# Expert weights preloaded and copied on chip in a table-driven mixture-of-experts kernel

### What does this kernel compute?

```python
h = tok_ref(x, ...)                                  # embedding of a token, D = 128
h = h + attn_ref(layernorm(h), W_qkv, ...)           # softmax((q - k) * SCALE) * v, then W_proj
# h + ffn(layernorm(h)):
logits = xt @ Ws + bs                                # E = 8 experts
probs = softmax(logits); prob_max = max(probs)
onehot = one_hot(argmax(probs))
y = vmap(lambda w1, b1, w2, b2: gelu(xt @ w1 + b1) @ w2 + b2)(W1, b1, W2, b2)   # F = 512
out = einsum('te,etd->td', onehot, y) * prob_max[:, None]
```

### What was edited?

All eight `w1` blocks are loaded at the start into `w1_sb` in one transfer, and the SyncE loads inside the steps are gone. VectorE copies the block of each of steps 1 to 11 into `w1_now` (`stage`); steps 0 and 12 have a fixed expert and tile and read `w1_sb` directly. On TensorE `up(0)` stands within the second part of the sort, `up(1)` before the third, and so on. `logits` and `best` lie in PSUM, and the tables for ties are full size, so `onehot` and `less` take one instruction each instead of two. The largest probability (`lsum`, `pmax`) is computed after the early sort matrices. GpSimd splits the first five table tiles, VectorE only the last. The first round of look-ups has 512 tokens per tile instead of 1,024, and `acc` starts with steps 0 and 1 at b = 5. The core of the diff:

```diff
-FIRST_TOKENS = 2 * MM_BANK * P
+FIRST_TOKENS = MM_BANK * P
...
-    WEIGHED = {5: (0, 3), 6: (3, 6), 7: (6, 8)}
+    WEIGHED = {5: (0, 2), 6: (2, 5), 7: (5, 8)}
     WEIGHED.update((b, (b, b + 1)) for b in range(8, STEPS - 1))
+    STAGED = {0: (4, 5), 2: (6, 7, 8), 3: (9, 10, 11)}
...
-        w1_now = sb("w1_now", [P, STEPS, F + FC])
+        w1_sb = sb("w1_sb", [P, E, F + FC])
+        w1_now = sb("w1_now", [P, STEPS - 2, F + FC])
+        w1_step = [w1_sb[:, 0, :]] + [w1_now[:, k, :] for k in range(STEPS - 2)] + [w1_sb[:, E - 1, :]]
...
+        logits = ps[:, 0, 256:256 + TILES * E].rearrange("p (t e) -> p t e", e=E)
+        best = ps[:, 0, 320:320 + TILES * (E + 1)].rearrange("p (t e) -> p t e", e=E + 1)
...
-            sp.dma_start(w1_now[:, 0, :], w1[:, 0, :]).then_inc(w1_in[0], 16)
+            sp.dma_start(w1_sb[:, :, :], w1[:, :, :]).then_inc(w1_in, 16)
             sp.dma_start(w2_sb[:, :, :, :], w2[:, :, :, :]).then_inc(w2_in, 16)
-            sp.dma_start(w1_now[:, STEPS - 1, :], w1[:, E - 1, :]).then_inc(w1_in[STEPS - 1], 16)
...
-            sp.wait_ge(steps_done, 1)
-            for k in range(1, STEPS - 1):
-                e = sp.value_load(step_expert[0:1, k:k + 1], min_val=max(0, k - TILES + 1), max_val=min(k, E - 1))
-                sp.dma_start(w1_now[:, k, :], w1[:, bass.ds(e, 1), :].rearrange("p a n -> p (a n)")
-                             ).then_inc(w1_in[k], 16)
-                if k == 2:
-                    sp.wait_ge(source_cast, 1)
-                    sp.dma_start(row_places.rearrange("(p t) n -> p (t n)", p=P),
-                                 source_int[:, :, 0]).then_inc(places_out, 16)
+            sp.wait_ge(source_cast, 1)
+            sp.dma_start(row_places.rearrange("(p t) n -> p (t n)", p=P),
+                         source_int[:, :, 0]).then_inc(places_out, 16)
...
+            for t in range(TILES - 1):
+                pool.wait_ge(tab_done, t + 1)
+                pool.tensor_tensor(tab_rest[:, t, :], acc_rows[:, t, :], acc_high[:, t, :], ALU.subtract
+                                   ).then_inc(rest_done, 1)
+                pool.wait_ge(rest_done, t + 1)
+                pool.tensor_tensor(tab_low[:, t, :], tab_rest[:, t, :], tab_mid[:, t, :], ALU.subtract
+                                   ).then_inc(low_done, 1)
+                pool.wait_ge(low_done, t + 1)
...
             xT_copy(1)
             gelu(0)
+            gelu(1)
             xT_copy(2)
-            gelu(1)
+            gelu(2)
             xT_copy(3)
-            for b in range(2, STEPS):
+            for b in range(3, STEPS):
                 gelu(b)
                 if b == 7:
                     act.wait_ge(acc_in, 16)
...
                         ins = act.activation(last_id[k * QUARTER:k * QUARTER + LAST, :], row_id[0:LAST, TILES - 1, :],
                                              ACT.Copy)
                     ins.then_inc(last_ids, 1)
-            high(TILES - 1)
-            mid(TILES - 1)
+            last_high_and_mid()
...
-            SORTED = (1, 3, 3, 4)
+                experts[b] = pe.value_load(step_expert[0:1, b:b + 1], min_val=max(0, b - TILES + 1),
+                                           max_val=min(b, E - 1))
+
+            def one(b, number):
+                return slice(number, number + 1) if b in (0, STEPS - 1) else bass.ds(number, 1)
+
+            SORTED = (1, 2, 3, 3, 4)
 
             def up(b):
-                pe.wait_ge(w1_in[b], 16)
+                if b in (0, STEPS - 1):
+                    pe.wait_ge(w1_in, 16)
+                else:
+                    pe.wait_ge(w1_staged, b)
                 if b < len(SORTED):
                     pe.wait_ge(xT_done, SORTED[b])
                 if b >= 2:
                     pe.wait_ge(gelu_done, FC * (b - 1))
-                tile = b - experts[b]
                 for c in range(FC):
-                    mm = pe.matmul(ps_hid[b % 2][:, c, :], w1_now[:, b, c * P:(c + 1) * P],
-                                   xT[:, bass.ds(tile, 1), :], start=True, stop=True)
+                    mm = pe.matmul(ps_hid[b % 2][:, c, :], w1_step[b][:, c * P:(c + 1) * P],
+                                   xT[:, one(b, b - experts[b]), :], start=True, stop=True)
                 mm.then_inc(up_done, 1)
...
             keep_warm(4)
             sort(0)
-            sort(1)
+            sort(1, 0, 2)
+            up(0)
+            sort(1, 2)
+            pe.wait_ge(steps_done, 1)
+            expert(1)
+            up(1)
+            sort(2)
             pe.wait_ge(w2_in, 16)
-            pe.wait_ge(steps_done, 1)
-            expert(0)
-            expert(1)
-            up(0)
-            sort(2)
-            up(1)
             down(0)
+            expert(2)
+            up(2)
+            down(1)
             sort(3)
-            for b in range(2, STEPS):
-                expert(b)
+            for b in range(3, STEPS):
+                if b < STEPS - 1:
+                    expert(b)
                 up(b)
                 down(b - 1)
-            picking((0, 1), 0, True)
+            picking((0,), 0, True)
             down(STEPS - 1)
             for t in range(1, TILES):
-                picking((0, 1), t, True)
-            for c in range(2, MM_BANKS):
+                picking((0,), t, True)
+            for c in range(1, MM_BANKS):
                 for t in range(TILES):
                     picking((c,), t, False)
...
-            dve.wait_ge(lexp_done, 1)
-            then(dve.tensor_reduce(lsum[:, :, :], lexp[:, :, :], AX.X, ALU.add))
-            dve.reciprocal(pmax[:, :, :], lsum[:, :, :]).then_inc(pmax_done, 1)
...
+            dve.wait_ge(lexp_done, 1)
+            then(dve.tensor_reduce(lsum[:, :, :], lexp[:, :, :], AX.X, ALU.add))
+            dve.reciprocal(pmax[:, :, :], lsum[:, :, :]).then_inc(pmax_done, 1)
+            dve.wait_ge(steps_done, 1)
+            dve.wait_ge(w1_in, 16)
+
+            def stage(k):
+                dve.tensor_copy(w1_step[k], w1_sb[:, bass.ds(experts[k], 1), :].rearrange("p a n -> p (a n)")
+                                ).then_inc(w1_staged, 1)
+
+            experts = {0: 0, 1: expert(1)}
+            stage(1)
             for t in SORT_ORDER:
                 sort_picking(t, SORT_EARLY, ROWS)
+            for k in (2, 3):
+                experts[k] = expert(k)
+                stage(k)
...
             for b in range(STEPS - 1):
-                if b + 3 < STEPS:
-                    experts.append(expert(b + 3))
                 add_bias(b)
+                for k in STAGED.get(b, ()):
+                    experts[k] = expert(k)
+                    stage(k)
                 if b == 1:
                     clip_tokens()
                 if b == 5:
                     step_weights()
                 for k in range(*WEIGHED.get(b, (0, 0))):
+                    if 8 <= b < 6 + TILES:
+                        picking(b - 6, 0, FIRST_TOKENS)
                     weigh_step(k)
-                if b >= 8:
-                    rest_and_low(b - 8)
-                if 6 <= b < 6 + TILES:
-                    picking(b - 6, 0, FIRST_TOKENS)
-            rest_and_low(TILES - 2)
+                    if 6 <= b <= 7 and k == WEIGHED[b][0]:
+                        picking(b - 6, 0, FIRST_TOKENS)
             t, b = TILES - 1, STEPS - 1
...
-            rest_and_low(t)
+            rest_and_low_of_last()
```

More of the change, by code:

```diff
@@ L139, in build @@
         neg_half = sb("neg_half", [P, 2])
-        tie_rank = sb("tie_rank", [P, E])
+        tie_rank = sb("tie_rank", [P, TILES, E])
+        tie_less = sb("tie_less", [P, TILES, E])
         row_no = sb("row_no", [P, TILES])
@@ L235, in build @@
         PICK_BANKS = (0, 1, 6, 7, 2)
-        phases_in, vel_loaded, scale_in, con_in, emb_in, w_in, rw_in, w2_in, b2_in, tok_loaded, mm_loaded = (
+        phases_in, vel_loaded, scale_in, con_in, emb_in, w_in, rw_in, w1_in, w2_in, b2_in, tok_loaded, mm_loaded = (
             sem(n) for n in ("phases_in", "vel_loaded", "scale_in", "con_in", "emb_in", "w_in", "rw_in",
-                             "w2_in", "b2_in", "tok_loaded", "mm_loaded"))
-        w1_in = [sem(f"w1_in{k}") for k in range(STEPS)]
+                             "w1_in", "w2_in", "b2_in", "tok_loaded", "mm_loaded"))
+        w1_staged = sem("w1_staged")
         zeros_set = sem("zeros_set")
         consts_set = sem("consts_set")
+        ties_set = sem("ties_set")
         cols_scaled = sem("cols_scaled")
@@ L318, in build @@
         low_done = sem("low_done")
+        last_rest_done = sem("last_rest_done")
+        last_low_done = sem("last_low_done")
         table_out = sem("table_out")
@@ L384, in _ @@
             pool.memset(ones_bf[:, :], 1.0)
-            pool.memset(onehot[:, TILES - 1, :], 0.0)
-            pool.memset(less[:, TILES - 1, :], 0.0)
-            pool.iota(tie_rank[:, :], [[-1, E]], base=E, channel_multiplier=0, allow_small_or_imprecise_dtypes=True)
+            pool.memset(tie_rank[:, TILES - 1, :], 0.0)
```

(73 more changed lines are left out.)

25 lines of the change are left out of this document (9 added, 16 removed).

### Where does the old version spend its time?

How to read it: one execution, slowest core, us unless ns; L and a number is a source line. 1 busy time by engine, 2 the same in 40 slices (tenths; PEclk the granted TensorE clock), 3 DMA queues, 4 the chain that set the end, 5 groups by cost and what they waited for, 6 DMA issues and landing times.

```text
span 88.8 us, 2176 instructions
## 1 busy us (share of the span) xinstructions
PE 73.9 (83%) x709; PEld 61.8 (70%) x711; DVE 49.1 (55%) x171; ACT 35.3 (40%) x101; POOL 46.8 (53%) x73
## 2 busy tenths in 40 slices
PE   4999975687899179669999999989999999999300
PEld 1484533354686037649999999979999999999200
DVE  1388899867999999500062245677889950000000
ACT  3893561113153471254377569754502040220200
POOL 7307441710078868787788777840000377777730
PEclk9999999965999999999999999999999999999995
DMA  1767999940000000797996800001010017475562
GB/s 33 182 214 281 316 419 410 381 171 0 4 7 0 0 0 0 186 182 203 328 294 193 269 13 8 4 1 59 30 37 30 7 42 268 147 235 161 166 195 100
DMA packets 7315, 12.38 MB, mean 139 GB/s; under 512 B 1640, under 2 KB 3884, under 8 KB 7048
## 3 DMA queue, kind: packets, MB, share of 16 engines
q1 hardware_dynamic: 5498, 9.71, 33.4%
q0 software_dynamic: 1008, 1.14, 5.3%
q10 hardware_dynamic: 798, 1.38, 4.1%
HBM read 9.39 MB, written 2.84 MB: 138 GB/s over the span
## 4 chain that ended last, share of the span: by engine, by line
PE 37%; DVE 26%; POOL 14%; issue 10%; ACT 3%; DVEq 2%; DMA 2%; POOLq 1%
POOL attention L473 12%; PE ps L758 8%; PE ps L767 6%; PE ps L608 6%; PE ps L738 5%; DVE acc L1086 5%; PE ps L617 3%; DVE attention L867 2%; PE ps L660 2%; PE ps L643 2%; DVE pick L1108 2%; DVE y L1074 2%; POOL rstd L411 2%; DMA table_rows<-acc 2%; POOLq L101 1%
## 5 line engine op out<-in xcount | busy, mean ns | idle before, releaser
L473 POOL DMA_INDIRECT attention<-table_rows,tok_place x12 | 11.4, 949 | 14.7 <-DMA table_rows<-acc 11.3
L565 ACT ACTIVATE act_hid<-ps,w_now 128x128 f32<-128x128 f32 x52 | 14.9, 369 | 10.5 <-PE ps L758 10.5
L758 PE MATMUL ps<-xT,w_now 128*128 (+1 forms) x104 | 14.1, 279 | 1.8 <-ACT xT L558 1.5
L465 POOL DMA_INDIRECT tok_place<-row_places,tok x12 | 12.6, 1052 | 3.7 <-issue 3.7
L758 PEld LDWEIGHTS ps<-xT,w_now 128*128 128x128 f32 x104 | 12.6, 192 | 2.4 <-issue 2.4
L767 PE MATMUL ps<-w_sb,act_hid 128*128 (+1 forms) x104 | 13.9, 276 | 0.0
L767 PEld LDWEIGHTS ps<-w_sb,act_hid 128*128 128x128 f32 x104 | 12.6, 192 | 0.1
L608 PE MATMUL ps<-zeros 128*128 128x512 bf16 x29 | 10.5, 474 | 1.2 <-DVE zeros L842 1.2
L1074 DVE TENSOR_TENSOR y<-ps,b_sb 128x128 f32<-128x128 f32 x12 | 3.5, 290 | 13.2 <-PE ps L767 11.8
L410 POOL TENSOR_SCALAR ve<-mv 128x2 f32<-128x2 f32 (+1 forms) x7 | 1.8, 264 | 15.4 <-DVE mv L862 14.2
L785 PE MATMUL ps<-acc,pick 128*128 128x128 bf16 x100 | 9.1, 220 | 0.0
(11 more groups left out here) (155 smaller groups left out, 125.4 us busy)
## 6 DMA issues: line engine op xcount, KB each, us to landing
w_now<-w SPq DMA_DIRECT2D x13, 258.0 KB, 4.4
w_sb<-w SPq DMA_DIRECT2D x1, 2048.0 KB, 13.1
mm_in<-x_mm SPq DMA_DIRECT2D x1, 1280.0 KB, 8.1
out<-attention ACTq DMA_DIRECT2D x5, 256.0 KB
b_sb<-b SPq DMA_DIRECT2D x1, 512.0 KB, 13.8
out<-attention SPq DMA_DIRECT2D x2, 256.0 KB
acc<-rows_by_expert SPq DMA_DIRECT2D x1, 390.0 KB, 4.5
table_rows<-acc SPq DMA_DIRECT2D x5, 64.0 KB, 1.5
```

The source lines that it names most:

```text
L465: pool.indirect_dma_start(out=tok_place[:, j:j + 1], out_offset=None, in_=row_places.ap()[:, :], in_offset=bass.IndirectOffsetOnAxis(ap=to ...
L473: pool.indirect_dma_start(out=got[:, j, :], out_offset=None, in_=table_rows.ap()[:, :], in_offset=bass.IndirectOffsetOnAxis(ap=tok_place[: ...
L565: act.activation(act_hid[:, b % 2, c, :], ps_hid[b % 2][:, c, :], ACT.Gelu, bias=w1_now[:, b, F + c:F + c + 1]).then_inc(gelu_done, 1)
L758: mm = pe.matmul(ps_hid[b % 2][:, c, :], w1_now[:, b, c * P:(c + 1) * P], xT[:, bass.ds(tile, 1), :], start=True, stop=True)
```

### How fast was the old version?

| what | us |
|---|---|
| median of three runs | 89.88 |
| the profiled execution: its own time, its span | 90.59, 88.8 |
| TensorE (PE) busy | 73.9 (83%) |
| VectorE (DVE) busy | 49.1 (55%) |
| ScalarE (ACT) busy | 35.3 (40%) |
| GpSimd (POOL) busy | 46.8 (53%) |
| DVE idle before L1074, ended by PE L767 | 11.8 |
| GpSimd idle before L473, ended by the DMA `table_rows<-acc` | 11.3 |
| last `pick` matmuls of the look-up on TensorE start | 82.54 |
| SyncE issues the load of `acc` | 47.7 |

### What did the forecast say?

GpSimd's gathers, waiting for the last update of acc, were taken to bound the kernel, TensorE's end close behind. That update comes 1.3 + 0.8 + 0.7 = 2.8 us sooner, plus perhaps 0.4: 3.2 us, so 86.7 us, range 85.4 to 88.6.

### What happened to the run time?

New time over old: 0.959, so faster.

The changed kernel takes 86.08 us (median of four runs, 85.91 to 86.45), the kernel before 89.69 us on the same chip (89.45 to 90.52): a ratio of 0.959, 95% interval 0.952 to 0.966. The span of the profiled execution falls from 88.8 to 84.4 us. One thing must be known to read the two spans: in the profiled execution of before, the granted TensorE clock was 0.59 and 0.56 from 18 to 22 us (about its 1.2 GHz level), in that of after it was 1.00 there. That fall is worth 1.07 of the 4.4 us: the third addition of the projection's result (VectorE, `wide_rows`) starts at 25.72 us before and 24.04 us after, and at 24.65 us in a kernel with the old front and no fall (the first experiment). The medians hold little of it: of seven runs of before on the chip of the first experiments six lie between 89.3 and 89.5 us.

A forecast was written before the change was run, and what follows sets the result against it.

The forecast's parts named there:

- GpSimd's gathers move with it: After the last table tile: GpSimd's chain of gathers was to move with the last update of acc, 3.2 us sooner.
- VectorE's lag behind the last `down`: Late expert steps: VectorE, nearly 1.8 us behind TensorE, was to follow within 0.5 us, making the last acc 1.3 sooner.
- TensorE's picks ahead of it: TensorE before the last down: only half the picks of tile 0 stand there, 0.7 us less.
- the new order of the first steps: TensorE's first steps: the two waits for xT, 0.67 and 0.80 us, partly filled, about 0.8 us won.
- the gate chain: Gate stages: a shorter chain was to bring the last acc perhaps 0.4 us sooner.
- The copies: VectorE: eleven added copies of 516 columns, about 0.4 us each, 4.5 us in all, mostly in idle time before L1074.
- the load of `acc` came sooner: No longer behind the w1 loads, it lets weighing start sooner; part of over 3 us off VectorE's backlog.
- TensorE's own end: TensorE's last picks and output: end moves only by about 1.2 us, which should still fit under GpSimd's chain.

The follow-up runs named there:

- the first experiment: The changed kernel with logits and best in SBUF, onehot and less in two instructions each, and GpSimd's first residual early again: 87.56 us, ratio 0.980.

### Why was the prediction right?

**The time was right, the sum was right by terms that cancel.** Forecast was that the last update of `acc` comes 3.2 us sooner, that GpSimd's gathers move with it, and so 86.7 us; measured were 3.6 us by the medians and 86.08 us. In the traces the last update came 5.96 us sooner, 4.89 us without the fall of the clock in the profile of before, and 1.03 us of that was lost again before the first gather. The forecast's terms against the traces: VectorE's lag behind the last `down` 1.3 us (measured 1.66), TensorE's picks ahead of it 0.7 (0.68), the new order of the first steps 0.8 (0.40 up to the fourth `up`, and not by the order), the gate chain 0.4 (1.78 for all that lies ahead of the sort). TensorE's shorter waits in the steps behind the fourth `up` (0.37) and the loss of 1.03 us had no term. That the too small gain and the missing loss largely cancelled was luck.

**The main cause: VectorE no longer lags behind TensorE at the end of the expert steps.** The prediction said so: the table's last update sets when GpSimd may gather, and it is late because VectorE does splits, picks and weighing in the late steps. With the end of the steps changed (splits on GpSimd, a first round of 512 tokens, weighing rescheduled, VectorE's register loads done early), w1 loaded by SyncE, the old order and the old front, the kernel took 86.26 us against 89.42 us typical of before; by the traces 0.85 of these 3.2 us came from the later largest probability and the fixed first step, which it kept. Put the other way, with splits, picks, weighing and register loads put back into the changed kernel it took 89.29 us. The time from the start of the last `down` to the last update fell from 2.87 to 1.21 us (forecast 1.3 less, measured 1.7 less), and TensorE's picks ahead of the last `down` from 1.36 to 0.68 us (forecast 0.7).

**What the prediction left out of that cause: the register loads.** Before, VectorE loads an expert number into a register in each of the first ten steps, and it can stand in its way. The chain of waits of the kernel before, at the update of step 2's result and the next bias:

```profile
54.72 0.32 DVE acc L1086
55.04 0.03 issue
55.08 0.20 DVEq L1053
55.28 0.04 issue
55.32 0.02 DVEq L1053
55.34 0.05 issue
55.39 0.07 DVEq L1074
55.46 0.05 issue
55.51 0.30 DVE y L1074
```

From 55.04 to 55.51 us no operation runs, with 0.22 us in the load's line (L1053). In the two steps behind it a pick runs meanwhile, and the line has at most 0.04 us of the chain. The change does these loads beside the copies, in the first steps.

The kernel's time alone shows too little of the two parts: putting back the splits, picks and weighing cost 0.55 us, the loads 0.48 us (with the end changed and w1 on SyncE), both together 3.2 us. Part of the difference is that the last write of the table took 1.39 instead of 2.39 us once the splits were back on VectorE. The time from the start of the ninth `up` to the last update, which holds neither the front nor the table write, shows more. It is 10.92 us after; with splits, picks and weighing put back it is 1.78 us more, and the loads add 0.52 us (11.39 against 10.87 us). In the kernel of before, which has both, it is 3.10 us more (14.02 us), and with both put back into the changed kernel 14.43 us. So the first part has the larger effect, and the two together cost some 0.8 us more than their sum. VectorE waits 0.55 to 0.83 us in each late step of the changed kernel, which hides much of one of them; with both, TensorE waits too. In the kernel with both put back, the doubled loads cost another 0.86 us ahead of the ninth `up`, a part of its 3.2 us that the kernel of before doesn't have.

**The gate chain was sized at 0.4 us; what lies ahead of the sort gave 1.8.** Of it 0.61 us had no term: the change also holds back GpSimd's first residual until VectorE's second norm is done, so that the third addition of the projection's result comes 0.61 us sooner. 0.33 us are the largest probability moved behind the sort matrices, and 0.84 us the gate chain itself. With `logits` and `best` in SBUF, `onehot` and `less` in two instructions each and the first residual early, as before, the changed kernel took 87.56 instead of 86.08 us, 1.48 us more. Two things are at work. One is company: two norms of VectorE take 1.36 us beside a GpSimd residual and 0.60 us without it, and two 48-column operations 0.42 and 0.65 us beside GpSimd's splits and 0.22 and 0.21 us once their operand lies in PSUM. The other is fewer instructions: `onehot` and `less` take 0.67 us in four and 0.24 us in two. The Trainium skill, page "SBUF — State Buffer", section "Who interferes with whom", says that VectorE and GpSimd share one pair of SBUF ports, held for a whole instruction, by VectorE for its fast copies and `tensor_scalar` and, against a GpSimd operation that reads SBUF, for any with two SBUF inputs; the rows of the norms and of the 48-column operations agree. That is also the likely reason why the update of `acc` took 0.55 instead of 0.35 us beside the moved splits, which cost nothing since VectorE was waiting. Company moves on with the schedule: the two norms behind `less` took 0.59 us with the old front, 0.89 us in the profile of the change and 1.25 us in six other kernels with the same front, so the gate chain's 0.84 us may be 0.5 in another execution.

**The new order of the first steps was sized at 0.8 us and gave nothing that these runs show.** The wait of 0.67 us before `up(0)` is gone in a kernel with the old order as well, in which the first step is fixed; so it wasn't the order that won it but most likely the fixed step, the one edit at this place. (The profile of before puts this wait down to a copy of sorted rows that `up(0)` doesn't need.) The wait before `up(1)` is 0.68 us in the new order and 0.79 us in the old. From VectorE's first sort matrix to the fourth `up` it was 12.41 us before, 12.01 us after, and 11.89 and 11.90 us with the old order and w1 on SyncE, with the new front and with the old. With the order alone put back the kernel took 87.06 us on a chip where the intervals can't tell it from the change.

**The copies were priced at 0.4 us each, and as if hidden.** They take 0.43 us (the conversion of 2,560 columns in 1.48 us, from which the price was said to come, gives 0.30 by width), but each has a register load ahead of it, so one follows the other every 0.75 us; three of them fill more than a step of 1.79 us, the bias of step 4 is late, and TensorE loses 0.35 us before the ninth `up`. With w1 loaded by SyncE inside the steps and the old order the kernel took 84.79 us, 1.29 us faster than the change: the part after which the change is named loses time. Of the 1.29 us, 0.66 lie between the last update and the first gather (3.54 against 2.88 us). That the load of `acc` came sooner bought nothing, against the prediction.

**A loss was not foreseen.** The last write of the table took 2.39 instead of 1.39 us, which took back 1.0 us. It took 2.35 to 2.46 us in the three kernels with both preloaded w1 and splits on GpSimd, 1.7 to 2.0 us in the four with the splits on GpSimd and w1 on SyncE, and 1.38 to 1.56 us in the three with preloaded w1 and splits on VectorE. So both have a part. With the splits on GpSimd the last write also follows the one before it after some 1.0 instead of 1.7 to 2.1 us; which of these makes it slow was not tested.

The steps from kernel to kernel are 89.42 - 3.16 (end of the steps, later probability, fixed first step) - 1.47 (front, 86.26 against 84.79 us) + 1.29 (w1 part and order) = 86.08 us. This sum closes by its making, since each term is the difference of two medians in one chain, in part of different chips; what supports it is that the front was measured twice (1.48 and 1.47 us) and the end put back gave 3.2 us again. What of the 1.29 us is the copies, the preload or the wait on them is open: copies of the same size that nobody waits for, without the preload, gave 85.34 us, with an interval that overlaps 84.79. A run with the preload and no copies wasn't made.

**The forecast of the end held for the change, but with a wrong size.** TensorE's own end was to move by only 1.2 us and still fit under GpSimd's. Its last picks start 3.60 us earlier in the profiles, 2.53 us without the fall of the clock: all that was won ahead of the sort and in the steps counts there too. GpSimd's gathers still end last, with TensorE's look-up close behind. In the four kernels with the splits on GpSimd and w1 on SyncE, at 84.79 to 86.74 us, the look-up on TensorE ends the kernel.

### What carries over to other kernels?

Count an engine's register loads and waits with its operations where it follows another at equal pace: a gap like the 0.47 us above doesn't show as busy time and adds to its lag. Undoing one part of a change can show little in the kernel's time because another part covers for it or a transfer gives time back: compare the stretch that the part acts on, too; put the part alone into the old kernel as well, and both together back into the new. Before work is moved to GpSimd, look which VectorE operations will stand beside it: put it where VectorE waits, or their operand in PSUM, and look again at what then stands beside it.

### What did the runs show of the hardware?

In the page of rows by line, a register load from SBUF on VectorE's queue takes 298 to 561 ns by the rows of the kernel before, with 183 ns of register operations behind it:

```profile
L1053 DVEq TENSOR_LOAD <-step_expert x13: 298/311/561, 36.8 to 61.0; - x13
L1053 DVEq FUSED_REGOPS  x13: 183/183/209, 37.4 to 61.3; - x13
```

A fall of the granted clock to 0.5 to 0.6 for 2 to 4 us near 18 us came and went between kernels whose TensorE work up to there is the same; it was worth 0.73 us in the profile with w1 on SyncE and 1.07 us in the profile of before. In one other kernel it came from 30 to 34 us (0.61 and 0.53). The cause was not looked for.
